# Graph attention, four layers: the division by the softmax denominators moved from VectorE to ScalarE, between its signs for two rounds

### What is the reference?

```python
e = leaky_relu(f1[:, None] + f2[None, :], 0.2)      # 4096 x 4096 for each head
e = where(adj > 0, e, NEG)
h = softmax(e, axis=-1) @ Wh                        # Wh: 4096 x 64 (8 heads) or x 128 (4 heads)
x = layernorm(x + out)                              # elu on out in layers 1 and 2
```

### What was edited?

The helper `normalise` moves from VectorE's program to ScalarE's. There it is one activation for each of the CB tiles of 128 target nodes (16 tiles of 64 columns with 8 heads, 8 tiles of 128 columns with 4), with the reciprocal as the scale of each partition. It stands after the signs of the next block's first round. `AHEAD` goes from 3 to 4 pairs, so that all signs of that round come before it.

```diff
         def _(act):
-            AHEAD = 3
+            AHEAD = PAIRS
...
+            def normalise(m):
+                act.wait_ge(rden_ready, ONE + m + 1)
+                out = res.rearrange("p (c d) -> p c d", c=CB)
+                for c in range(CB):
+                    last = nc.scalar.activation(out[:, c, :], part[:, 0, c // CPB, c % CPB, 0:D], ACT.Copy,
+                                                scale=rden[:, c // CPB, c % CPB:c % CPB + 1])
+                last.then_inc(res_ready, 1)
 
             def rounds(m, s, last):
...
                     for k in range(AHEAD):
                         signs(m + 1, 1 - s, 0, k)
+                normalise(m)
...
-            def normalise(m):
-                dve.wait_ge(rden_ready, ONE + m + 1)
-                nc.vector.tensor_tensor(res.rearrange("p (n q d) -> p n q d", n=NB, q=CPB), part[:, 0, :, :, 0:D],
-                                        rden[:, :, :].rearrange("p n (q o) -> p n q o", o=1)
-                                        .to_broadcast([P, NB, CPB, D]), ALU.mult).then_inc(res_ready, 1)
...
                 low_part(m + 1, 0, 1)
-                normalise(m)
                 pair(m + 1, 0, 2, (m + 1, 1))
...
             invert(BLOCKS - 1)
-            normalise(BLOCKS - 1)
```

### What does the profiler show before the change?

The page is one execution under the profiler, slowest core; times in us unless marked ns, Lnnn a source line. Parts: engine busy times, 40 slices in busy tenths (PEclk is TensorE's granted clock), DMA queues, the critical chain, the costliest instruction groups (busy, mean ns, idle before and its releaser), DMA issues. The chain is left out here.

```text
span 4522.2 us, 201719 instructions
## 1 busy us (share of the span) xinstructions
PE 3903.5 (86%) x85794; PEld 3513.9 (78%) x85794; DVE 3684.6 (81%) x5589; ACT 2955.0 (65%) x2084; POOL 234.6 (5%) x104
## 2 busy tenths in 40 slices
PE   6869999999997778999999999586999999998680
PEld 3449999999997338999999999334999999998350
DVE  7879999999997868999999999795666666666657
ACT  3568889888886438888988888343555555554421
POOL 1310000000000230000000000042000000000000
PEclk9989999999998899999999999798999999999775
DMA  8964344444442644444444443453232232321625
GB/s 323 371 226 153 146 153 157 163 151 148 154 156 108 236 163 155 155 153 156 151 150 155 160 153 135 148 192 136 81 109 88 87 109 83 119 84 63 228 95 216
DMA packets 375364, 697.17 MB, mean 154 GB/s; under 512 B 92000, under 2 KB 190304, under 8 KB 363008
## 3 DMA queue, kind: packets, MB, share of 16 engines
q1 hardware_dynamic: 371072, 688.01, 41.9%
q10 hardware_dynamic: 4224, 8.39, 0.5%
HBM read 242.35 MB, written 118.42 MB: 80 GB/s over the span
## 5 line engine op out<-in xcount | busy, mean ns | idle before, releaser
L1178 ACT ACTIVATE y<-f1b,f 128x2048 int8<-128x2048 f32 (+1 forms) x1536 | 2546.1, 1713 | 799.7 <-DVE T L1217 739.3
L1312 PE MATMUL acc<-val,S 128*128 x40960 | 1832.0, 202 | 41.8 <-DVE S L1214 16.6
L1312 PE MATMUL acc<-val,T 128*128 x40960 | 1788.5, 201 | 0.0
L1312 PEld LDWEIGHTS acc<-val,S 128*128 128x128 bf16 x40960 | 1660.0, 99 | 65.9 <-issue 57.7
L1312 PEld LDWEIGHTS acc<-val,T 128*128 128x128 bf16 x40960 | 1629.0, 99 | 0.0
L1207 DVE TENSOR_TENSOR y<-y,mask 128x1024 int32<-128x1024 int32 (+1 forms) x768 | 800.1, 1042 | 61.0 <-ACT y L1178 36.6
L1214 DVE TENSOR_SCALAR S<-w,beta 128x2048 bf16<-128x2048 int16 (+1 forms) x768 | 508.7, 662 | 174.2 <-PE acc L1312 162.0
L1217 DVE TENSOR_SCALAR T<-w,beta 128x2048 bf16<-128x2048 int16 (+1 forms) x768 | 509.5, 663 | 124.3 <-PE acc L1312 93.6
L1217 DVE TENSOR_SCALAR T<-y,beta 128x2048 bf16<-128x2048 int16 (+1 forms) x768 | 507.2, 660 | 103.7 <-PE acc L1312 103.6
L1214 DVE TENSOR_SCALAR S<-y,beta 128x2048 bf16<-128x2048 int16 (+1 forms) x768 | 506.5, 659 | 4.2 <-PE acc L1312 4.0
L975 POOL TENSOR_TENSOR vh<-vf,vh 128x1040 f16<-128x1040 f32 (+1 forms) x64 | 156.2, 2451 | 2669.3 <-ACT vh L934 2669.3
(11 more groups left out here) (186 smaller groups left out, 1867.1 us busy)
## 6 DMA issues: line engine op xcount, KB each, us to landing
w<-y SPq DMA_DIRECT2D x512, 512.0 KB, 2.9
adj_raw<-in_adj SPq DMA_DIRECT2D x64, 1024.0 KB, 8.1
w<-y SPq DMA_DIRECT2D x256, 256.0 KB, 2.3
values<-vh SPq DMA_DIRECT2D x64, 520.0 KB, 2.9
val<-values SPq DMA_DIRECT2D x64, 520.0 KB, 4.5
f1b<-f_rows SPq DMA_DIRECT2D x32, 1024.0 KB, 5.0
attended<-part SPq DMA_DIRECT2D x48, 512.0 KB, 4.8
values<-vh SPq DMA_DIRECT2D x32, 516.0 KB, 2.7
```

The source lines that it names most:

```text
L1178: nc.scalar.activation(sign_byte[k][:, 1 - byte, :], f1b[s][:, 0, :], ACT.Sign, bias=f12[:, U * jq + 2 * k + byte, bass.ds(H + h, 1)]).the ...
L1312: last = nc.tensor.matmul(acc[:, c // CPB, at:at + D1], M[u % 2][:, c * P:(c + 1) * P], val[:, U * jq + u, v0:v0 + D1], start=False, stop= ...
```

### How long did it take before?

| what | value |
|---|---|
| median of 3 runs | 4524.88 us (4517.48 to 4531.09) |
| the profiled execution | 4523.98 us, span 4522.2 us |
| TensorE matmul busy | 3903.5 us (86%) |
| VectorE busy | 3684.6 us (81%) |
| ScalarE busy | 2955.0 us (65%) |
| signs, L1178 on ScalarE | 2546.1 us in 1536 |
| matmuls with S and T, L1312 | 1832.0 and 1788.5 us |
| mask, L1207 on VectorE | 800.1 us in 768 |

### Did it help?

Slower: a run takes 4.9% more time than it did.

The changed kernel takes 4745.77 us (median of 4 runs, 4741.49 to 4747.5) against 4523.24 us for the kernel before in the same comparison: a ratio of 1.0489, 95% interval 1.0471 to 1.0508. It is slower by 4.9%, about 222 us. The forecast was 4650 us, with a range that ended at 4710 us.

What follows compares the result with a forecast made beforehand. The prediction took TensorE, VectorE and ScalarE as nearly in balance in the eight-head layers, with time lost between blocks. Losses of 111 us (eight-head), 15 us (four-head) and some 5 us (tails) led to 4650 us, range 4585 to 4710.

Steps and rivals of the forecast that it cites:

- The chain: Eight-head block boundaries: second-round signs wait for reciprocals and copies, VectorE's mask stands 3.7 us later, TensorE runs dry.
- The strongest way to the other side: All 45 boundaries: signs' lead of two pairs swallows the delay, VectorE's freed 1.22 us count; about 4470 us; faster 0.05.
- The copies: ScalarE's 16 small operations per block (8 in the four-head layer), priced at 199 ns each, about 3.2 us.
- the eight-head term: 3.7 us lost at each of 30 inner boundaries of the eight-head layers, 111 us.
- The clock: TensorE's clock falling after each new stall: only in the case of a 180 us loss.
- a bad case of 180 us in all: Loss if TensorE's clock falls after each new stall: 180 us.
- The four-head layer: ScalarE has spare time there; about 1 us lost in each of 15 boundaries, 15 us.
- The tails: Three tails, where ScalarE's 3.2 us replace VectorE's 1.22 us: some 5 us lost.

### Why the direction was right and the size was wrong

**Main cause.** A block is one head by a range of target nodes, done in four rounds; in each, ScalarE's signs are masked by VectorE and made into S and T for TensorE. ScalarE's signs for a block's second round used to begin before the reciprocals of the block before were there. In the changed kernel they stand behind the reciprocals and behind 3.93 us of copies. At the boundary between two blocks that was taken apart, VectorE's mask that needs them starts 15.90 us after the sums are first read, where it was 11.53 us. TensorE runs dry for 4.99 us and resumes at a granted clock of 0.50, that is at 1.2 GHz and not at 2.4 GHz. Over the two eight-head layers TensorE's idle time grew by 147.5 us and the same matmuls were busy for 51.3 us more. With all copies kept on ScalarE and only one pair of signs put ahead of them, the kernel took 4533.65 us (1.0034 of the kernel before), and not 4745.77 us (1.0489). So 4.5 of the 4.9% hang on the place. That doesn't make the copies free in the better place: there TensorE's idle time in the two layers was 21.0 us longer than in the kernel before, and its matmuls were busy for 19.8 us less, at a granted clock of 0.97 and 0.98 in place of 0.95.

**The chain: right, but for one reason given in it.** The forecast said that VectorE would stand at the second round's first mask, that TensorE's queue of two matrices of each kind would not cover it, and that VectorE's freed 1.22 us would bring nothing. The trace shows VectorE waiting 6.04 us at that mask and TensorE 4.99 us behind it. The strongest way to the other side, that the signs' lead of two pairs would swallow the delay, did not happen. There was a lead, and it was too short. In the kernel before, these signs are made here, 0.80 us before the sums are first read:

```profile
1091.65 3.90 ACT L1178 ACTIVATE y<-f1b,f 128x2048 int8<-128x2048 f32 x2 [0.27 <-DVE T L1217]
```

They were ready at 1095.55, and the mask took them up at 1103.98: a lead of 8.4 us. In the changed kernel they begin 11.88 us after the sums are first read, 12.7 us later than before. Of that 12.7 - 8.4 = 4.3 us go beyond the lead, and the mask comes 4.4 us late. The forecast also said that ScalarE cannot win the time back since its pace, 4.0 us a pair of units, is TensorE's. Behind the copies ScalarE made eight signs in 15.24 us, 3.8 us a pair. It is TensorE, at 4.0 us a pair and with next to no idle time inside a block (busy for 15.87 of 16 us in a later round), that cannot win it back; ScalarE's spare time is where the copies fit once they stand behind a pair of signs.

**The copies: a little small.** They were priced at 199 ns each, 3.2 us, from an activation of the same width. They measured 333 ns (median of one), and 16 took 3.93 us: from start to start (3.93 - 0.33) / 15 = 0.240 us. With the signs starting 3.84 us after the first copy, the mask came 4.4 us late where 3.7 us was forecast. That is 0.7 us for each of 30 boundaries, about 20 of the 88 us by which the eight-head term fell short. The Trainium skill, in ScalarE: Activation LUTs, section What ACT_TABLE_LOAD costs, gives 186 ns plus 0.833 ns per element, about 93 ns more for an operand that points to a value per partition, and about 93 ns of overlap between neighbours. For 64 columns and one such scale that is an estimate of 332 ns each and 239 ns from start to start. The trace agrees with both, at 333 and 240 ns. The row of 199 ns that the forecast took is a copy without a scale per partition.

**The clock: the term that failed.** The sum had 3.7 us for each boundary of an eight-head layer, 111 us, and put the clock at nothing. It kept a fallen clock for a bad case of 180 us in all, and even that is short of the 222 us. The two eight-head layers lost 99.9 + 98.9 = 198.8 us, 6.6 us for each of the 30 blocks; 51.3 us of it are slower matmuls. A set below is the 32 matmuls that TensorE does with one S or T, usually in 1.0 us. At the boundary that was taken apart, the stall is 4.99 us, and the four sets of matmuls behind it take 6.61 us in place of 4.0, 2.6 us more. The first sets of the block, slow before too, are slow for less long and give back 0.6 us: their first four take 5.6 us, where they took 6.2 us. The sum is 7.0 us against a block that measured 78.5 us in place of 71.7. A slow stretch follows the pause at all 30 boundaries of the two layers. With 15 of the 16 copies left out, TensorE stood for 1.27 us at the boundary looked at, the clock stayed at 1.00, and the kernel took 4552.24 us: a block got 5.6 us shorter by 3.6 us of copies less, of which 2.1 us are faster matmuls. With TensorE kept busy through the same wait by matmuls into unused columns, the clock was 1.00 behind it, and the least disturbed block took 76.1 us; that kernel as a whole took 4726.19 us, since the edit brought pauses of its own, and says no more. The kernel before showed this cost already, and the forecast passed over it. Its trace has TensorE stand for 3.0 us while the sums are read, and then a granted clock of 0.53 in the next 6 us:

```profile
1095.03 0.37 PE L1322 MATMUL acc<-ident_bf 128*128 128x2 bf16 x8 [3.02 <-DVE part L1246]
```

```profile
1095.00:1101.00 6.00, 5.72 (x109) 5.62 (x110) 5.03 (x7) 1.01 (x2) 0.00 (x0) 0.53 0.22 87
```

The Trainium skill, in TensorE: Matmul & The Clock Gate, section What's actually happening, has the clock at either 1.2 or 2.4 GHz by how busy the engine has been of late; the trace agrees, with 0.50 after the stall and 1.00 in the rounds behind it.

**The four-head layer: the number came out, without a working behind it.** About 1 us for each of 15 boundaries was forecast, 15 us, from no more than that ScalarE has spare time there; the layer lost 16.1 us. The copies take 2.44 us per block. TensorE stands for 9.2 us in 13 blocks until S is there, 1.1 us at most, and its matmuls are busy for 6.8 us more, which the forecast had put at nothing here too. The loss isn't firm either: in the kernel with the first round taken out of TensorE's loop, the same copies in the same place went with a layer of 971.0 us, 0.7 us over the kernel before. That the sum came so near is in part luck.

**The tails.** Some 5 us were forecast for the three last blocks. Spans outside the 15 blocks of each layer grew by 217.5 - 214.9 = 2.6 us.

Of the 222 us, then, about 199 us are the boundaries of the eight-head layers, 16 us those of the four-head layer, and the rest lies between the layers and in the spread of the runs.

### What carries over to other kernels?

Work that moves to an engine with idle time is free only where it stands in that idle time: look up what the engine does next, who waits for that, and how late it already was. Here 3.93 us of copies per block cost 4.9% in front of one pair of signs and 0.3% behind it. An early start of the work that gives way is a lead that can be read off the trace, here 8.4 us; only what goes beyond it costs. Where a new stall of TensorE follows from an estimate, look in the trace for a stall of like length and price the clock behind it as well, in the likeliest case and not only in the worst.

### What did the runs show of the hardware?

- A stall of 4.99 us of TensorE was followed by a granted clock of 0.50 in the next 6 us, one of 2.15 us by 0.72, and one of 1.27 us by 1.00. Behind the 4.99 us of idle time the slow matmuls cost 2.6 us more.
- A copy of 128x64 with a scale per partition took 333 ns on ScalarE and one of 128x128 took 387 ns, but back to back they started every 240 ns (16 in 3.93 us) and every 293 ns (8 in 2.44 us). The time of one overstates a row of them.
- Taking one round out of TensorE's loop and adding matmuls raised the instruction queue's packets from 26 to 370, and TensorE paused 38 us for its own issue in 1000 us, against 3.2 us.
